# Pair products in half-feature tiles of four pairs, with the halves of every second batch added by DMA

### What does this kernel compute?

```python
e = jnp.stack([tbl_f[ids[:, f]] for f in range(40)], axis=1)   # (2048, 40, 64)
p, q = e[:, rowidx], e[:, colidx]                              # the 780 pairs i < j
z = jnp.einsum('bie,fie,bif->bi', p, param, q)                 # param: (64, 780, 64)
h = jnp.concatenate([z, dense_ctx], axis=1)                    # (2048, 796)
h = jnp.maximum(h @ W_top1 + b_top1, 0.0)                      # 796 -> 512
h = jnp.maximum(h @ W_top2 + b_top2, 0.0)                      # 512 -> 256
y = h @ W_top3                                                 # 256 -> 1
```

### What does the change do?

A step now makes tiles of four pairs by 32 features (half of them), and a "unit" is the two steps that make both halves for the same four pairs ("pair" and "own" units of one step hold what is left). There are still 195 steps in a chunk. Units go in batches of two, "plain" and "added" in turn where both units are of two steps. For an added batch GpSimd issues one DMA, SBUF to SBUF with an addition, of the second halves (1 MB) to the first, and TensorE sums the result; for a plain one, and for added ones of the first chunk with d under 5, TensorE sums both halves. ScalarE lays the fields out for the half tiles (eight copies for each group of four fields). Transposes, gathers and layers stand at other steps, w has three slots, and several buffers share memory.

```diff
+for _d in range(QUADS):                      # QUADS = 10
+    FIRST.append(len(STEPS))
+    for _m in range(2 * _d):
+        UNITS.append((len(STEPS), len(STEPS) + 1))
+        STEPS += [("half", _d, _m, 0), ("half", _d, _m, 1)]
+    UNITS.append((len(STEPS),))
+    STEPS.append(("pair", _d, 2 * _d))
+    if _d % 2 == 1:
+        UNITS.append((len(STEPS),))
+        STEPS.append(("own", _d))
...
+SUM_LAG, ADDED_LAG = 2, 10
+def _batches():
+    out, u, after_plain = [], 0, False
+    while u < NU:
+        both = [STEPS[UNITS[v][0]][0] for v in range(u, min(u + 2, NU))]
+        if after_plain and both == ["half", "half"] and UNITS[u + 1][1] < NS - 9:
+            out.append(("added", range(u, u + 2)))
+        else:
+            out.append(("plain", range(u, min(u + 2, NU))))
+        after_plain = out[-1][0] == "plain"
+        u += 2
+    return out
+DUE = [UNITS[units[-1]][-1] + 1 + (ADDED_LAG if kind == "added" else SUM_LAG) for kind, units in BATCHES]
...
-G_SLOTS, W_SLOTS, T_SLOTS, R_SLOTS = 10, 4, 3, 8
+G_SLOTS, W_SLOTS, T_SLOTS, QH_SLOTS = 10, 3, 3, 3
+PLAIN_SLOTS, ADDED_SLOTS = 7, 2
...
+def by_dma(c, b):
+    kind, units = BATCHES[b]
+    return kind == "added" and (c > 0 or STEPS[UNITS[units[0]][0]][1] >= 5)
...
+    for k in range(KP):                      # transposes of the first chunk
+        d = k // 2
+        if k < 2:
+            n = 0
+        elif k < 10:
+            n = max(FIRST[d] - 3, FIRST[d - 1])
+        else:
+            n = {5: 36, 6: 52, 7: 76, 8: 98, 9: 118}[d] + 8 * (k % 2)
+        turn(0, n, k, 0)
...
+            def add_halves(c, b):
+                s = ADDED_SLOT[c, b]
+                pool.wait_ge(product_ready, c * NS + UNITS[BATCHES[b][1][-1]][-1] + 1)
+                pool.dma_start(first_half[:, s, :, :, :], second_half[:, s, :, :, :], accum_op=ALU.add)\
+                    .then_inc(halves_added[s], 16)
...
+            for c in range(CHUNKS):
+                for u in range(NU):
+                    if u == BATCHES[BATCH_OF[u]][1][-1] and by_dma(c, BATCH_OF[u]):
+                        add_halves(c, BATCH_OF[u])
+                    for row in LOOKUPS.get((c, u), []):
+                        lookup(*row)
...
+            def lay_halves(c, d):
+                i = c * (QUADS - 1) + d - 1
+                act.wait_ge(q_ready, c * KP + 2 * d + 2)
...
+                for a in range(4):
+                    field = q[64 * (a % 2):64 * (a % 2) + 64, q_place(c, 2 * d + a // 2), :]
+                    for s in range(2):
+                        last = nc.scalar.copy(q_half[EH * a:EH * a + EH, i % QH_SLOTS, s, :],
+                                              field[EH * s:EH * s + EH, :])
+                last.then_inc(halves_ready, 1)
...
+            def sum_features(c, b):
+                kind, units = BATCHES[b]
+                if b in FIRST_OF and c + BLOCK_OF[b] > 0:
+                    pe.wait_ge(z_ready, c * NZ + BLOCK_OF[b])
+                if by_dma(c, b):
+                    pe.wait_ge(halves_added[ADDED_SLOT[c, b]], 16 * ADDS[c, b])
+                else:
+                    pe.wait_ge(product_ready, c * NS + UNITS[units[-1]][-1] + 1)
+                summands = []
+                for half in range(2):
+                    for u in units:
+                        if half == len(UNITS[u]) or half == 1 and by_dma(c, b):
+                            continue
+                        if kind == "plain":
+                            tiles = plain[:, PLAIN_SLOT[c, UNITS[u][half]], :, :]
+                        else:
+                            tiles = (second_half if half else first_half)[:, ADDED_SLOT[c, b], u - units[0], :, :]
+                        summands += [(u, h, tiles[:, h, :]) for h in range(2)]
+                groups = [Z_PLACE[u, h][1] for u, h, _ in summands]
+                for i, (u, h, tile) in enumerate(summands):
+                    blk, grp, r = Z_PLACE[u, h]
+                    weights = ones4[:, 28 - r:60 - r] if len(pairs_of(u, h)) == 4 else ones2[:, 30 - r:62 - r]
+                    last = nc.tensor.matmul(z_ps[32 * grp:32 * grp + 32, :], weights, tile,
...
```

More of the change, by code:

```diff
@@ L12 @@
 KP = FIELDS // 2
[L16 to L28, removed]
+QUADS = FIELDS // 4
+EH = E // 2
+STEPS, UNITS, FIRST = [], [], []
+for _d in range(QUADS):
[8 more added lines that the diff above has]
+        STEPS.append(("own", _d))
+NS, NU = len(STEPS), len(UNITS)
+UNIT_OF = [u for u, steps in enumerate(UNITS) for _ in steps]
+OWN = [n for n, step in enumerate(STEPS) if step[0] == "own"]
+SUM_LAG, ADDED_LAG = 2, 10
[10 more added lines that the diff above has]
+    return out
+BATCHES = _batches()
+NB = len(BATCHES)
+BATCH_OF = [b for b, (_, units) in enumerate(BATCHES) for _ in units]
+DUE = [UNITS[units[-1]][-1] + 1 + (ADDED_LAG if kind == "added" else SUM_LAG) for kind, units in BATCHES]
+ORDER = sorted(range(NB), key=lambda b: (DUE[b], b))
+PLACE = {b: place for place, b in enumerate(ORDER)}
 GRAN = 1024
 W_COL = [0]
-for _k, _m in STEPS:
-    W_COL.append(W_COL[-1] + (P if _m is not None else 2 * P))
+for _step in STEPS:
+    W_COL.append(W_COL[-1] + (2 * P if _step[0] == "own" else P))
 NW = W_COL[-1] // GRAN
-G_SLOTS, W_SLOTS, T_SLOTS, R_SLOTS = 10, 4, 3, 8
-TWICE = 12
+G_SLOTS, W_SLOTS, T_SLOTS, QH_SLOTS = 10, 3, 3, 3
+PLAIN_SLOTS, ADDED_SLOTS = 7, 2
+TWICE = 8
 PIECES = H1 // P + H2 // P + 1
@@ L42, in pair_index, with pairs_of @@
     return i * FIELDS - i * (i + 1) // 2 + j - i - 1
[L45 to L57, removed]
+def pairs_of(u, h):
+    step = STEPS[UNITS[u][0]]
+    if step[0] == "half":
+        return [(2 * step[2] + h, 4 * step[1] + a) for a in range(4)]
+    if step[0] == "pair":
+        return [(2 * step[2] + h, 4 * step[1] + 2 + a) for a in range(2)]
+    a = 2 * step[1] - 2 + 2 * h
+    return [(2 * a + 2, 2 * a + 3), (2 * a, 2 * a + 1)]
@@ new lines, with _z_places, rows @@
+Z_PLACE, Z_ROWS, BLOCK_OF, OPENS, CLOSES = {}, {}, {}, {}, {}
+def _z_places():
+    def rows(units, width):
+        out = [0] * 4
+        for u in units:
+            for h in range(2):
+                out[(2 * (u - units[0]) + h) % width] += len(pairs_of(u, h))
+        return out
+    blk, filled = 0, [0] * 4
+    for b in ORDER:
+        units = BATCHES[b][1]
+        if max(x + y for x, y in zip(filled, rows(units, 4))) > 32:
+            blk, filled = blk + 1, [0] * 4
+        BLOCK_OF[b] = blk
+        filled = [x + y for x, y in zip(filled, rows(units, 4))]
+    last = [b for b in ORDER if BLOCK_OF[b] == blk]
+    for b in ORDER:
+        for u in BATCHES[b][1]:
+            for h in range(2):
+                nth = 2 * (u - BATCHES[b][1][0]) + h
+                grp = (4 * last.index(b) + nth) % 3 if b in last else nth
+                at = (BLOCK_OF[b], grp)
+                Z_PLACE[u, h] = at + (Z_ROWS.get(at, 0),)
+                Z_ROWS[at] = Z_ROWS.get(at, 0) + len(pairs_of(u, h))
+                OPENS.setdefault(at, b)
+                CLOSES[at] = b
+    return blk + 1
@@ new lines, with _product_slots @@
+NZ = _z_places()
+assert max(Z_ROWS.values()) <= 32
+LAST_OF = [[b for b in ORDER if BLOCK_OF[b] == blk][-1] for blk in range(NZ)]
+FIRST_OF = [[b for b in ORDER if BLOCK_OF[b] == blk][0] for blk in range(NZ)]
+def by_dma(c, b):
+    kind, units = BATCHES[b]
+    return kind == "added" and (c > 0 or STEPS[UNITS[units[0]][0]][1] >= 5)
+PLAIN_SLOT, ADDED_SLOT, BEFORE, ADDS = {}, {}, {}, {}
+def _product_slots():
+    plain, added, adds = [], [], [0] * ADDED_SLOTS
+    for c in range(CHUNKS):
+        for b, (kind, units) in enumerate(BATCHES):
+            if kind == "added":
+                ADDED_SLOT[c, b] = len(added) % ADDED_SLOTS
+                if len(added) >= ADDED_SLOTS:
+                    BEFORE[c, b] = added[-ADDED_SLOTS]
+                added.append((c, b))
+                adds[ADDED_SLOT[c, b]] += by_dma(c, b)
+                ADDS[c, b] = adds[ADDED_SLOT[c, b]]
+                continue
+            for n in range(UNITS[units[0]][0], UNITS[units[-1]][-1] + 1):
+                PLAIN_SLOT[c, n] = len(plain) % PLAIN_SLOTS
+                if len(plain) >= PLAIN_SLOTS:
+                    BEFORE[c, b, n] = plain[-PLAIN_SLOTS]
+                plain.append((c, b))
@@ L60, in q_place @@
+_product_slots()
 def q_place(c, k):
     return c % 2 * TWICE + k if k < TWICE else TWICE + k
[L64 to L78, removed]
+TURNS, HALVES = {}, {}
@@ new lines, in _turns, with turn, halve @@
+def _turns():
+    def turn(c, n, k, of):
+        TURNS.setdefault((c, n), []).append((of, k))
+    def halve(c, n, d, of):
+        HALVES.setdefault((c, n), []).append((of, d))
+    for k in range(KP):
[7 more added lines that the diff above has]
+        turn(0, n, k, 0)
+        if k % 2 == 1 and d > 0:
+            halve(0, n, d, 0)
+    for c in range(1, CHUNKS):
+        for k in range(TWICE):
+            turn(c - 1, 136 + 7 * k if c == 1 else 108 + 10 * k, k, c)
+        for d in (1, 2):
```

(190 more changed lines are left out.)

47 lines of the change are left out of this document (28 added, 19 removed).

### What does the profiler show before the change?

The page is one execution under the profiler, slowest core; times in us unless marked ns, Lnnn a source line. Parts: engine busy times, 40 slices in busy tenths (PEclk is TensorE's granted clock), DMA queues, the critical chain, the costliest instruction groups (busy, mean ns, idle before and its releaser), DMA issues.

```text
span 1331.8 us, 16649 instructions
## 1 busy us (share of the span) xinstructions
PE 1284.0 (96%) x6864; PEld 456.6 (34%) x6864; DVE 902.3 (68%) x783; ACT 166.2 (12%) x217; POOL 604.7 (45%) x646
## 2 busy tenths in 40 slices
PE   0699999999999999999999999999999999999999
PEld 0233333333333333333343333333334333333333
DVE  0377777777527788778715878877761777888870
ACT  0111102001111101000121110100121110100101
POOL 7777777777777771666622660466500000000000
PEclk9899999999999999999999999999999999999999
DMA  5122222222212221222201221222210111111100
GB/s 170 42 60 74 75 74 74 74 60 75 59 43 74 75 74 55 70 71 72 66 14 42 79 63 49 61 70 71 70 32 16 49 48 48 48 48 48 33 0 1
DMA packets 37795, 77.34 MB, mean 58 GB/s; under 512 B 14404, under 2 KB 14404, under 8 KB 37576
## 3 DMA queue, kind: packets, MB, share of 16 engines
q1 hardware_dynamic: 17232, 55.26, 13.0%
q0 software_dynamic: 20480, 21.01, 6.9%
q10 hardware_dynamic: 8, 0.01, 0.0%
HBM read 76.22 MB, written 0.01 MB: 57 GB/s over the span
## 4 chain that ended last, share of the span: by engine, by line
PE 93%; POOL 4%; issue 1%; DMA 0%; ACT 0%
PE t_ps L351 50%; PE z_ps L365 27%; PE t_ps L378 6%; POOL rows L211 4%; PE x_ps L331 3%; PE t_ps L390 2%; PE t_ps L345 1%; PE t_ps L346 1%; PE t_ps L381 1%; PE t_ps L352 1%; PE t_ps L398 1%; DMA rows<-tbl,ids_sb 0%; DMA ids_sb<-ids 0%; ACT z_last L249 0%; ACT y_sb L265 0%
## 5 line engine op out<-in xcount | busy, mean ns | idle before, releaser
L314 DVE TENSOR_TENSOR product<-t_ps,q 128x1024 f32<-128x1024 f32 x760 | 878.9, 1216 | 297.8 <-PE t_ps L352 297.8
L211 POOL DMA_INDIRECT rows<-tbl,ids_sb x640 | 604.1, 944 | 355.9 <-issue 185.6
L352 PE MATMUL t_ps<-q,w 64*128 64x512 f32 x1520 | 713.6, 608 | 0.0
L351 PE MATMUL t_ps<-q,w 64*128 64x512 f32 x1520 | 713.0, 607 | 0.0
L351 PEld LDWEIGHTS t_ps<-q,w 64*128 64x128 f32 x1520 | 262.7, 187 | 395.1 <-DVE product L314 199.9
L365 PE MATMUL z_ps<-product,ones 128*32 128x512 f32 x3120 | 378.3, 599 | 0.0
L352 PEld LDWEIGHTS t_ps<-q,w 64*128 64x128 f32 x1520 | 262.7, 187 | 0.0
L365 PEld LDWEIGHTS z_ps<-product,ones 128*32 128x32 f32 x3120 | 82.0, 109 | 267.7 <-DVE product L314 143.4
L231 ACT COPY q<-x_ps 128x512 f32<-128x512 f32 x80 | 46.8, 585 | 662.1 <-PE x_ps L331 662.1
L331 PE MATMUL x_ps<-ident,rows 128*128 128x128 f32 x320 | 54.6, 295 | 44.8 <-DMA rows<-tbl,ids_sb 44.8
L314 DVE TENSOR_TENSOR product<-t_ps,own_q 128x1024 f32<-128x1024 f32 x20 | 24.5, 1224 | 93.7 <-PE t_ps L346 93.3
(11 more groups left out here) (21 smaller groups left out, 89.6 us busy)
## 6 DMA issues: line engine op xcount, KB each, us to landing
w<-w_steps SPq DMA_DIRECT2D x100, 512.0 KB, 3.4
rows<-tbl,ids_sb POOLq DMA_INDIRECT x640, 2.4
w_sb<-w SPq DMA_DIRECT2D x1, 1792.0 KB, 10.7
w_sb<-w SPq DMA_DIRECT2D x1, 512.0 KB, 11.3
ids_sb<-ids SPq DMA_DIRECT2D x1, 240.0 KB, 8.9
z_last<-dense_t SPq DMA_DIRECT2D x1, 128.0 KB, 8.7
ids_sb<-ids SPq DMA_DIRECT2D x1, 80.0 KB, 2.1
y<-y_sb ACTq DMA_DIRECT2D x4, 2.0 KB
```

What stands on the lines that cost most here:

```text
L211: nc.gpsimd.indirect_dma_start(rows[:, s, t, h * E:(h + 1) * E], None, tables[2 * k + h], bass.IndirectOffsetOnAxis(idx, axis=0)).then_inc ...
L314: nc.vector.tensor_tensor(product[:, i % R_SLOTS, :, :], t_ps[:, SLOT_OF[c, n] % T_SLOTS, :, :], by, ALU.mult)\
L351: nc.tensor.matmul(out[:, 0, :], ws[0:64, 0:P], x[0:64], start=True, stop=True)
L352: last = nc.tensor.matmul(out[:, 1, :], ws[64:128, 0:P], x[64:128], start=True, stop=True)
```

### How fast was the old version?

| What | Before |
|---|---|
| Time, median of three runs (lowest to highest) | 1333.61 us (1333.57 to 1333.64) |
| Profiled execution: time, span | 1333.64 us, 1331.8 us |
| TensorE matmul busy | 1284.0 us (96%) |
| VectorE busy | 902.3 us (68%) |
| GpSimd busy | 604.7 us (45%) |
| ScalarE busy | 166.2 us (12%) |
| Mean granted TensorE clock | 0.997 |
| Chain that ended last, by engine | PE 93%, POOL 4%, issue 1% |

### What happened to the run time?

The kernel now needs 1.2% more time.

The changed kernel takes 1350.01 us, the median of four runs (1348.73 to 1352.11), beside 1333.62 us before: a ratio of 1.0124, with a 95% interval of 1.0107 to 1.0142. It is slower by 16.4 us (1.2%). The forecast was 1308 us, faster.

The account below looks back on a forecast made before the run. TensorE was taken to bound the kernel: 1334 us before, less 43 for sums, plus 11 for the start and 6 for VectorE, gave 1308 us, range 1286 to 1345 us; faster 0.70, same 0.07, slower 0.23.

Parts of the forecast that it names:

- Passes of sums: TensorE's sums into z_ps: about 49 rounds fewer of 390, at 0.87 us each, a gain of 43 us.
- The rounds that batches with units of one step half fill: TensorE's sums: eleven batches a chunk half fill a round, so 57 rounds fewer, not 79, before the last block's share.
- The last block of z_ps: TensorE's sums: three groups in place of four there bring the rounds saved from 57 to about 49.
- More changes between kinds of work: TensorE's switches between steps and sums: no term of their own in the forecast.
- The price of a round: TensorE's two rounds of sums take 1.92 us, or about 0.9 us a round with the switch.
- The adds: GpSimd's adding DMAs: each must land within about 11 us; 6.8 us estimated for a plain copy of 1 MB.
- The start: First chunk, paced by gathers: fields wanted earlier lose about seven steps, 11 us.
- VectorE as second limit: VectorE's products, 9.7 us per eight steps against TensorE's 9.9, should cost 5 to 8 us; 6 in the sum.
- The strongest rival: Adds take 13.6 us, TensorE waits 2.3 us at each of 79 sums, about 1490 us; slower in all 0.23.

### Why was the prediction wrong?

The change was forecast to make the kernel faster, 1308 us with a range of 1286 to 1345; measured were 1350.0 us beside 1333.6. The main cause: the new tiles and their order cost 69.0 us by themselves (with every sum on TensorE and no adding DMA the kernel took 1402.7 us), and the 79 adds win back only 52.7 us of that.

The step that failed is the sum, 1334 - 43 for sums + 11 for the start + 6 for VectorE. Two costs stand in it at nothing: more changes of TensorE between kinds of work (about 16 us) and adds that come late (13 us). And its gain of 43 us was 35.

The table divides the time of one profiled execution each, by the start times of TensorE's passes. A pass is the matmuls that start together, and is taken at its usual 0.43 us (0.11 for one of a transpose). Of what it takes beyond that, up to 0.12 us on each side of a change between steps, sums, transposes and layers, or between steps of different shapes, is put down to the change, and the rest to a wait for what comes next. Where to draw that line is a choice, so the rows are good to a few us.

| us | Forecast | Before | After | Difference | New tiles, no adds |
|---|---|---|---|---|---|
| up to the first product | +11, with the next row | 37.7 | 47.8 | +10.1 | 47.9 |
| waits for gathered fields after it | | 17.6 | 19.9 | +2.3 | 19.7 |
| passes of the sums | -43 | 335.0 | 299.9 | -35.1 | 367.7 |
| changes between kinds of work | 0 | 79.4 | 95.3 | +15.9 | 95.0 |
| waits ahead of sums | 0 | 1.2 | 19.3 | +18.1 | 6.0 |
| waits ahead of steps | +6 | 5.9 | 10.2 | +4.3 | 10.2 |
| span | | 1331.8 | 1346.8 | +15.0 | 1400.9 |

What is not in the rows (steps, transposes, layers, the end) differs by less than 1 us.

- **Passes of sums: gain mis-sized.** The prediction took 49 rounds of 0.87 us off TensorE, 43 us. The traces show 786 passes of sums before and 706 after, 40 rounds. A pass costs 0.43 us whether it fills four column groups of z_ps or one, and 168 of 706 passes are short, where 18 of 786 were. The rounds that batches with units of one step half fill were counted right, 88 such passes. The last block of z_ps, which has three groups, was put at 8 rounds and cost 17: forty passes there fill three groups and forty more fill one. With ten half-filled rounds a chunk left out the kernel took 1327.9 us, less than before the change; of the 34 us that these rounds hold, 22 were gained.
- **More changes between kinds of work: put at nothing.** The price of a round held the change to it, but no changes were added. TensorE changes 557 times between first and last product, 482 before, since transposes no longer stand next to sums. At a change the passes on both sides take longer: in the median 0.53 us where a run of steps begins or ends, and 0.54 where a run of sums ends (0.45 where it begins), in place of 0.43. With the sums of added batches due two steps later the changes were 531, and their row came to 90.9 us. The Trainium skill ("TensorEngine Tiling (Array Packing)", section "Key Properties") says that changing the tiling mode drains the engine; the longer passes at each border agree, though no run here took changes alone away.
- **The adds: put at nothing.** The prediction asked only whether an add lands within about 11 us and found it would. From its issue the add does, in a median of 7.8 us. But it goes out behind the gathers, in program order on GpSimd: eight gathers of 1.25 us and one add of some 1.0 us make 11 us for every eight steps, and TensorE's eight steps take 11.7 us in chunk 1, waits included (242.1 us for its last 165 steps). GpSimd has hardly any slack there, an add is issued up to 5.3 us late, and TensorE stands for it at 14 sums, 13 us in all, in the first three of the four chunks. In the last, with 16 gathers left, no add is issued over 0.6 us late and no sum waits for one. Gathers spread more thinly were not tried. The Trainium skill ("DMA: Bandwidth & Descriptors", section "SWDGE vs HWDGE vs iDMA") states that accumulating in a DMA is for GpSimd's queue alone; every add of this trace is on it, and so are all gathers. The other 5 us of waits ahead of sums are there without adds too; four of them, 0.9 us each, are for ScalarE's copy of z_ps.
- **The start: right in size.** It was put at 11 us, from gathers that come one double field in 9.9 us. The working was loose: it took the tenth double field being wanted at step 27 and not 36 for about seven steps, which are nine. The first product comes 10.1 us later because it needs four double fields and not three. The old kernel, with nothing but its first transposes moved to where the new order needs them, took 1345.9 us, 12.1 us more.
- **VectorE as second limit: right in size, by another way.** 5 to 8 us were set down, because fewer rounds on TensorE would leave VectorE no slack. Its waits rose by 4 us, but they are as long in the kernel without adds, which takes no round off: in the last chunk they fall in runs of more than four steps without a sum between them, so they come from the new order. With half of VectorE's work the changed kernel fell by 11.2 us and the old one by 1.2; that difference of 10 us may hold adds issued sooner, too. In the last chunk, where no sum waits for an add, the waits ahead of steps fell with it from 2.3 to 0.2 us.

The rows don't add up as savings. With the sums of added batches due two steps later the waits ahead of sums fell by 9 us, but the time only by 6.1, to 1343.9, because the sums then came less evenly and TensorE stood for VectorE. And the last chunk shows that late adds are not all of it: there no sum waits for an add, the sums take 23 passes fewer than before the change, about 10 us, and the chunk takes 309.9 us for 310.3 (four more double fields are transposed in it, some 2 us of the difference).

The strongest rival that was named, adds that take 13.6 us each and 1490 us in all, is not what happened. The slower side came from several smaller terms against a gain of 35.

### What carries over to other kernels?

Count TensorE's work in passes, not in matmuls: with column groups, a round that fills two of four costs a whole one, so a layout that leaves remainders pays for them in full. Count its changes between kinds of work too: 75 more of them went with 16 us here. When work moves to a queue that runs in program order, add up that queue's other work over the same steps: here eight gathers kept an add back by up to 5.3 us. The time from issue to landing says nothing of how long the issue itself waits. And price the new layout alone, without the part that is meant to pay for it; here it cost 69 us.

### What was not expected of the hardware?

A DMA that adds 1 MB from SBUF to SBUF (128 rows of 8 KB) took a median of 6.0 us from its first packet to its last, beside gathers and loads of weights, and occupied GpSimd for about 1.0 us; reading the destination as well didn't double it over the 6.8 us of two 512 KB loads.

The later start may have had a second price: in the two stretches from 33 to 66 and from 66 to 100 us TensorE was granted 0.84 and 0.95 of its clock, where it was 0.90 and 1.00 before. The old kernel with the new need for fields, which starts as late, had 0.84 and 0.91. The records of the clock show it at half, 1.2 GHz for 2.4, when it is not full: for 6.8 us from 53.7 us on before the change, and for 13.7 us from 55.7 us on after it. TensorE had been busy for 2.17 us of the first 33 in both, and from there to the fall for 9.3 us of 20.7 before and 8.0 us of 22.7 after. What this cost was not measured apart.
